# Cross-attention and quantized FFN: rows of scales among the weight pieces, code transfers each with a gate of their own, call orders rearranged

**Profiler page.** The page is one execution under the profiler, slowest core; times in us unless marked ns, Lnnn a source line. Parts: engine busy times, 40 slices in busy tenths (PEclk is TensorE's granted clock), DMA queues, the critical chain, the costliest instruction groups (busy, mean ns, idle before and its releaser), DMA issues.

```text
span 131.8 us, 2971 instructions; the slowest of 8 cores (125.0 to 131.8 us)
## 1 busy us (share of the span) xinstructions
PE 105.9 (80%) x1286; PEld 74.2 (56%) x1286; DVE 87.8 (67%) x133; ACT 52.5 (40%) x75; POOL 19.6 (15%) x29
## 2 busy tenths in 40 slices
PE   3993599899947999998009999999999895985470
PEld 3993389699847896898006455554344462532210
DVE  0027699998377986828201757966739679999862
ACT  3033434993496690259101603801300655641100
POOL 6007110000000000300000000000297059000040
PEclk9999779999999999999955999999999999999868
DMA  2999999969999489946996000000037801970026
GB/s 37 198 216 354 180 163 375 342 198 227 286 341 296 153 226 295 265 86 94 188 234 137 0 5 2 0 5 0 0 47 126 145 0 15 164 144 0 6 83 229
DMA packets 5772, 19.32 MB, mean 147 GB/s; under 512 B 640, under 2 KB 640, under 8 KB 5760
## 3 DMA queue, kind: packets, MB, share of 16 engines
q1 hardware_dynamic: 4896, 15.99, 44.3%
q0 software_dynamic: 864, 3.15, 13.2%
HBM read 21.23 MB, written 1.05 MB: 169 GB/s over the span
## 4 chain that ended last, share of the span: by engine, by line
issue 35%; DVE 24%; PE 17%; DMA 12%; POOL 7%; ACT 2%; SPq 0%; POOLq 0%
DMA x_res<-in_x 6%; DMA slot<-in_wq 6%; PE bank_l L379 5%; DVE wq_lo L758 4%; POOL wq_lo L1059 3%; PE bank_s L343 3%; DVE amax L862 3%; PE bank_s L505 3%; PE bank_s L354 2%; DVE xn L775 2%; DVE neg_max L802 2%; POOL rstd L1029 1%; PE bank_s L398 1%; POOL w_up_codes L1049 1%; DVE stats L763 1%
## 5 line engine op out<-in xcount | busy, mean ns | idle before, releaser
L379 PE MATMUL bank_l<-x_t_hi,wq_lo 128*128 128x128 f16 x128 | 22.1, 220 | 7.1 <-issue 7.1
L379 PE MATMUL bank_l<-x_t_hi,wq_hi 128*128 128x128 f16 x128 | 22.1, 220 | 0.6 <-DVE wq_lo L758 0.6
L379 PE MATMUL bank_l<-x_t_lo,wq_hi 128*128 128x128 f16 x128 | 22.0, 220 | 0.0
L461 PE MATMUL bank_l<-wo_hi,q_st 128*128 128x512 f16 x64 | 20.1, 380 | 0.0
L379 PEld LDWEIGHTS bank_l<-x_t_hi,wq_lo 128*128 128x128 f16 x128 | 12.6, 98 | 7.3 <-issue 7.3
L802 DVE TENSOR_REDUCE neg_max<-bank_s 128x4 f16<-128x512 f32 x16 | 9.9, 684 | 6.0 <-PE bank_s L398 6.0
L379 PEld LDWEIGHTS bank_l<-x_t_hi,wq_hi 128*128 128x128 f16 x128 | 12.5, 98 | 1.3 <-DVE wq_lo L758 0.7
L379 PEld LDWEIGHTS bank_l<-x_t_lo,wq_hi 128*128 128x128 f16 x128 | 12.6, 98 | 0.0
L636 ACT ACTIVATE probs<-bank_s 128x512 f32<-128x512 f32 x16 | 8.5, 602 | 9.9 <-PE bank_s L416 9.9
L461 PE MATMUL bank_l<-wo_lo,q_st 128*128 128x512 f16 x32 | 12.1, 379 | 0.0
L461 PEld LDWEIGHTS bank_l<-wo_hi,q_st 128*128 128x128 f16 x64 | 6.3, 98 | 8.8 <-issue 1.0
(11 more groups left out here) (130 smaller groups left out, 198.8 us busy)
## 6 DMA issues: line engine op xcount, KB each, us to landing
slot<-in_wq SPq DMA_DIRECT2D x8, 512.0 KB, 7.6
slot<-in_wo SPq DMA_DIRECT2D x8, 512.0 KB, 6.2
probs<-in_ctx_t SPq DMA_DIRECT2D x2, 512.0 KB, 9.8
x_res<-in_x SPq DMA_DIRECT2D x2, 512.0 KB, 9.5
slot<-in_wv SPq DMA_DIRECT2D x2, 512.0 KB, 13.4
slot<-in_wk SPq DMA_DIRECT2D x2, 512.0 KB, 14.2
w_gate_codes<-in_w_gate POOLq DMA_DIRECT2D x2, 512.0 KB, 16.7
w_up_codes<-in_w_up POOLq DMA_DIRECT2D x2, 512.0 KB, 5.8
```

Of the source, the lines that this page charges most:

```text
L379: ins = nc.tensor.matmul(work_bank("q", b, t)[:, j * P:(j + 1) * P], wq_v[a][:, REP * t + j, kc, :], x_t_v[m][:, kc, b, :], start=(kc == 0 ...
L461: ins = nc.tensor.matmul(work_bank("wo", b, n)[:, :], o_t(a, b, c // REP)[:, (c % REP) * P:(c % REP + 1) * P], wo_v[m][:, c, n * HALF:(n + ...
```

**Old kernel.**

| what | value |
|---|---|
| time, median of 3 | 134.23 us (133.81 to 135.79) |
| profiled execution, its own time | 133.62 us |
| span of the slowest core (5) | 131.8 us |
| spans of cores 0 to 7 | 131.1, 127.3, 127.6, 130.9, 125.0, 131.8, 128.9, 125.2 us |
| busy on core 5: TensorE, VectorE, ScalarE, GpSimd | 105.9, 87.8, 52.5, 19.6 us |
| DMA | 19.32 MB, mean 147 GB/s |

**Computes.**

```python
# x (16,128,1024), ctx (16,128,1024), Wq, Wo (1024,1024), Wk, Wv (1024,256), float32
h = layernorm(x)
q = (h @ Wq) as 32 heads of 32;  k = (ctx @ Wk), v = (ctx @ Wv) as 8 heads of 32, each repeated 4 times
x = x + (softmax(q k^T / sqrt(32)) v) @ Wo
def quant(a, inv): s = max(max|a*inv| / 127, 1e-8); return clip(round(a*inv / s), -127, 127), s
y = layernorm(x).astype(bfloat16)
qg, sg = quant(y, inv_gate);  qu, su = quant(y, inv_up)
gate = (qg @ w_gate.T) * sg * s_wgate;  up = (qu @ w_up.T) * su * s_wup      # w_* hold integer codes, FF = 512
inter = clip(silu(gate) * up, -10, 10).astype(bfloat16)
qi, si = quant(inter, inv_inter)
out = x + (qi @ w_down.T) * si * s_wdown
```

**Patch.** The calls of each engine are put into another order. x of the first sequence and the first piece are loaded ahead of the context; x of the second comes behind piece 3. Three rows are loaded behind piece 11, two behind piece 16, and one behind piece 19; the pieces of Wo come in the order 13, 15, 12, 17, 16, 14, 19, 18. Each of the six code transfers waits for its own value of `w_lo`, and they are issued as up, down, gate. What is computed stays the same.

```diff
-CODES_BEHIND = 17
+CODES_BEHIND = {(0, 0): 8, (0, 1): 10, (1, 0): 12, (1, 1): 14, (2, 0): 16, (2, 1): 18}
@@ sync
-            load_ctx(0)
             load_x(0)
             load_piece(0)
+            load_ctx(0)
             load_piece(1)
-            load_x(1)
             load_ctx(1)
             load_piece(2)
-            for n in range(3, NW):
-                load_piece(n)
+            load_piece(3)
+            load_x(1)
+            load_piece(4)
...
+            load_piece(11)
             load_row(0)
             load_row(1)
             load_row(2)
+            load_piece(13)
+            load_piece(15)
+            load_piece(12)
+            load_piece(17)
+            load_piece(16)
             load_row(3)
             load_row(4)
+            load_piece(14)
+            load_piece(19)
             load_row(5)
+            load_piece(18)
@@ tensor
             xt(0, 0)
+            xt(0, 1)
             v(1, 0)
-            xt(0, 1)
+            k(1, 0)
             k(0, 0)
-            k(1, 0)
             v(0, 0)
-            xt(1, 0)
-            xt(1, 1)
             v(0, 1)
             v(1, 1)
             k(0, 1)
             k(1, 1)
+            xt(1, 0)
+            xt(1, 1)
...
             q(0, 1, 1)
+            q(0, 1, 2)
+            q(0, 1, 3)
             s(0, 0)
-            q(0, 1, 2)
             q(1, 0, 0)
-            q(0, 1, 3)
+            q(1, 0, 1)
             st(0, 0)
-            q(1, 0, 1)
             q(1, 0, 2)
+            q(1, 0, 3)
             s(0, 1)
             pv(0, 0)
             den(0, 0)
-            q(1, 0, 3)
+            q(1, 1, 0)
             st(0, 1)
-            q(1, 1, 0)
             q(1, 1, 1)
...
@@ scalar
             weights_hi(12)
             weights_hi(13)
-            weights_hi(14)
-            weights_hi(15)
-            weights_hi(16)
             exp(0, 0)
...
             r_out(0, 0)
+            o_hi_(0, 0)
+            weights_hi(14)
+            weights_hi(15)
+            weights_hi(16)
+            q_hi_(1, 1)
             weights_hi(17)
-            weights_hi(18)
-            weights_hi(19)
-            o_hi_(0, 0)
-            q_hi_(1, 1)
...
@@ vector
             weights_lo(12)
-            weights_lo(13)
-            weights_lo(14)
-            weights_lo(15)
             q_lo_(0, 1)
             max_(0, 4)
...
-            weights_lo(16)
             recip(0, 0)
             q_lo_(1, 0)
+            weights_lo(13)
+            norm(0, 0)
             max_(1, 0)
...
@@ gpsimd
-                if (u, half) == (0, 0):
-                    pool.wait_ge(w_lo, CODES_BEHIND)
+                pool.wait_ge(w_lo, CODES_BEHIND[u, half])
...
             rstd1_(1)
+            load_codes(1, 0)
+            load_codes(1, 1)
+            load_codes(2, 0)
+            load_codes(2, 1)
             load_codes(0, 0)
             load_codes(0, 1)
             rstd2_(0)
-            load_codes(1, 0)
             xs_(0, 1)
             xs_(0, 0)
-            load_codes(1, 1)
             rstd2_(1)
             xs_(1, 1)
-            load_codes(2, 0)
-            load_codes(2, 1)
```

More of the change, by code:

```diff
@@ L307, in store @@
                 sp.dma_start(out[b][:, cols], x_res[b][:, cols]).then_inc(stored, 16)
-            load_ctx(0)
             load_x(0)
             load_piece(0)
+            load_ctx(0)
             load_piece(1)
-            load_x(1)
             load_ctx(1)
             load_piece(2)
-            for n in range(3, NW):
-                load_piece(n)
+            load_piece(3)
+            load_x(1)
+            load_piece(4)
+            load_piece(5)
+            load_piece(6)
+            load_piece(7)
+            load_piece(8)
+            load_piece(9)
+            load_piece(10)
+            load_piece(11)
             load_row(0)
@@ L552, in _ @@
             den(0, 1)
+            pv(0, 1)
             st(1, 0)
-            pv(0, 1)
             wo_(0, 0, 0)
+            rb(0, 1)
             s(1, 1)
+            den(1, 0)
+            pv(1, 0)
+            wo_(0, 0, 1)
             wo_(0, 1, 0)
-            rb(0, 1)
-            wo_(0, 0, 1)
-            den(1, 0)
+            wo_(0, 1, 1)
             st(1, 1)
-            wo_(0, 1, 1)
             rb(1, 0)
-            pv(1, 0)
-            den(1, 1)
             wo_(0, 1, 2)
             wo_(0, 0, 2)
+            den(1, 1)
             wo_(0, 0, 3)
             wo_(0, 1, 3)
+            pv(1, 1)
             rb(1, 1)
-            pv(1, 1)
             wo_(1, 1, 0)
@@ L672, in _ @@
             weights_hi(0)
+            weights_hi(1)
             x_hi_(0, 0)
-            weights_hi(1)
             x_hi_(0, 1)
@@ L677, in _ @@
             weights_hi(2)
-            x_hi_(1, 0)
-            x_hi_(1, 1)
             weights_hi(3)
@@ L684, in _ @@
             weights_hi(7)
-            k_hi_(0)
-            v_out(1)
             weights_hi(8)
             weights_hi(9)
-            k_hi_(1)
             weights_hi(10)
             weights_hi(11)
+            k_hi_(0)
+            k_hi_(1)
             v_out(0)
+            x_hi_(1, 0)
+            x_hi_(1, 1)
             q_hi_(0, 0)
+            v_out(1)
             weights_hi(12)
             weights_hi(13)
-            weights_hi(14)
-            weights_hi(15)
-            weights_hi(16)
             exp(0, 0)
@@ L703, in _ @@
             exp(0, 3)
+            q_hi_(1, 0)
             exp(0, 4)
@@ L706, in _ @@
             exp(0, 6)
-            q_hi_(1, 0)
             exp(0, 7)
             r_out(0, 0)
+            o_hi_(0, 0)
[3 more added lines that the diff above has]
+            q_hi_(1, 1)
             weights_hi(17)
-            weights_hi(18)
-            weights_hi(19)
-            o_hi_(0, 0)
-            q_hi_(1, 1)
             exp(1, 0)
@@ L720, in _ @@
             o_hi_(0, 1)
+            weights_hi(18)
+            weights_hi(19)
             exp(1, 4)
@@ L731, in _ @@
             qt(0, 0, 0)
+            qt(0, 1, 0)
             qt(0, 0, 1)
-            qt(0, 1, 0)
             qt(0, 1, 1)
@@ L931, in _ @@
             weights_lo(1)
-            ln1_stats(1)
             x_lo_(0, 0)
             x_lo_(0, 1)
-            ln1_apply(1)
             c_lo_(1)
             weights_lo(2)
-            x_lo_(1, 0)
-            x_lo_(1, 1)
             weights_lo(3)
+            ln1_stats(1)
+            ln1_apply(1)
             weights_lo(4)
@@ L944, in _ @@
             weights_lo(7)
-            k_lo_(0)
             weights_lo(8)
-            k_lo_(1)
             weights_lo(9)
@@ L950, in _ @@
             weights_lo(11)
+            k_lo_(0)
+            k_lo_(1)
             q_lo_(0, 0)
+            x_lo_(1, 0)
+            x_lo_(1, 1)
             max_(0, 0)
@@ L970, in _ @@
             max_(1, 2)
+            o_lo_(0, 0)
             max_(1, 3)
-            norm(0, 0)
-            o_lo_(0, 0)
+            weights_lo(14)
+            weights_lo(15)
             recip(0, 1)
             q_lo_(1, 1)
-            weights_lo(17)
+            weights_lo(16)
+            norm(0, 1)
+            o_lo_(0, 1)
             max_(1, 4)
@@ L980, in _ @@
             max_(1, 7)
-            norm(0, 1)
-            o_lo_(0, 1)
             recip(1, 0)
+            weights_lo(17)
             weights_lo(18)
             weights_lo(19)
-            recip(1, 1)
             norm(1, 0)
             o_lo_(1, 0)
+            recip(1, 1)
             resid_(0, 0)
+            resid_(0, 1)
             ln2_half(0, 0)
-            resid_(0, 1)
             ln2_half(0, 1)
+            ln2_stats(0)
             norm(1, 1)
-            ln2_stats(0)
             ln2_apply(0)
```

**Effect.** New time over old: 1.038, so slower.

| kernel | median | ratio to the kernel before, 95% interval |
|---|---|---|
| before | 134.49 us (10 runs) | |
| changed | 139.97 us (10 runs, 136.36 to 143.91) | 1.038 [1.028, 1.048] |

The change makes the kernel slower by 3.8%; its fastest execution (136.36 us) is behind the slowest of the kernel before (135.79 us). The profiled execution of the changed kernel took 137.89 us, and its cores' spans are 130.9, 130.7, 129.5, 130.6, 136.1, 132.3, 134.0 and 135.4 us.

A forecast was written before the change was run, and what follows sets the result against it. TensorE was taken as busiest up to about 80 us, then one long vector chain; only waits could move. 134.2 - 6.5 (hole) - 0.5 (start) + 1.3 (rows ahead of pieces) = 128.5 us, range 124.5 to 132.5 us.

The forecast's parts named there:

- The hole at 60 to 70 us: Core 5's query products, line 379: TensorE's 7.1 us stop is an instruction load behind bulk traffic; 5 to 7 us go.
- The start: Start of the loads: x, said to land last at 9.07 us, is now first in the queue; up to 1 us gained.
- The price of the rows ahead of the pieces: Slow rows now ahead of pieces 13, 15 and 12, needed before first exponentials and second query tile: 1 to 2 us lost.
- The way to the other side: DMA engines full longer, piece 12 holds engines 4 us, instruction load caught 6 us: about 137 us; chance of slower 0.06.
- the 7 us that were predicted: Whole kernel: the forecast's gains, 6.5 us from the hole and 0.5 us at the start, before the 1.3 us loss.
- The codes: Code transfers spread from count 12 to 18 instead of a burst of two, part of the 5 to 7 us hole gain.

**Why the prediction was wrong.**

**Main cause of the measured outcome.** The three rows of scales that were moved behind the last Wq piece lie ahead of the Wo pieces in SyncE's queue, and piece 12, which ScalarE's list takes ahead of the first exponentials, lands 12.2 to 15.6 us after its request. ScalarE waits for it for 11.5 us on core 5 of the changed kernel, where the profile shows ScalarE busy for 0.00 of the 10 us from 40 to 50 us, and the first exponentials start there at 53.35 us instead of 46.83; over the eight cores they start 6.1 us later on average. With the rows put behind all pieces and the pieces in natural order, all else left changed, the kernel took 0.928 of the time before, against 1.038 for the change as a whole. With the rows in the changed places and only the pieces in natural order it took 1.013 (interval 0.999 to 1.027). So with the pieces in natural order, moving the rows last takes 8% off, the largest single effect in these runs.

The wait for piece 12 is not the whole of it. With pieces 12 and 13 ahead of the rows the wait shrank to 1.8 us at most, but the kernel still took 1.018: TensorE's waits for instructions rose to 4.0 to 8.1 us by core, and the last pieces still came late. The parts don't add up, either. With the pieces in the changed order and the codes spread, moving the rows last gave only 5 us (139.97 us to 134.57), and then the order of the pieces was worth 7 (134.57 to 127.84).

**The hole at 60 to 70 us: the cause right, the gain too large.** The prediction said that TensorE's unexplained stop of 7.1 us is an instruction load behind bulk traffic, and that 5 to 7 us of it would go. The longest such stop went from 1.4 to 7.1 us, by core, to at most 2.6 us. But there are now more of them: in sum they fell from 4.5 to 2.9 us on the average core, from 7.1 to 4.2 us on core 5, and nowhere by more than 3.7 us. What it is, is well supported. The stop of 7.10 us in the kernel before ends at 69.37 us, behind a 0.02 MB packet on the instruction queue at 67.0 to 67.5 us, and another of 5.78 us, in a kernel with pieces 12 and 13 ahead of the rows, ends at 61.92 us behind one at 59.0 to 59.5 us. The Trainium skill (Runtime: NRT & Kernel Launch, section Instruction fetch mechanics) says that an engine's instructions come in blocks of 16 KiB through a DMA queue of its own. By that rule, the trace agrees in the queue and in the packet's size. The same section of the Trainium skill calls the cost of a block mostly hidden. Here each core had ten such packets and at most three stops of over 0.6 us, and the longest was 7.1 us, with the DMA share at 0.96. The measurement decides. That the data traffic delays the block is argued from where the stops fell, not shown.

**The start: no gain.** Up to 1 us was expected from x being loaded first, as x "landed last". It had not: on core 5 of the kernel before, ScalarE could begin the first weight piece only at 11.51 us, after x at 9.07 us. With the change x is there sooner (its statistics start at 4.11 us), but the first context half is there later (ScalarE's copy starts at 12.01 us instead of 6.99), and the first products of context and weights start at 16.48 us instead of 15.36. Over the eight cores, ScalarE reaches the last Wq piece at 36.4 us on average, 36.7 before.

**The price of the rows ahead of the pieces: the step that failed.** It was put at 1 to 2 us, without a working. The wait that it names is there, at the very place that it names, but it is 7.4 to 12.3 us long on the eight cores. Three things were left out of that term. First, the rows are slow to pass. These are the packets of core 5 of the kernel before from 60 to 64 us, when hardly anything but rows was in SyncE's queue, and from 50 to 56 us, with pieces in it:

```profile
DMA packets 232, 0.44 MB, mean 109 GB/s; under 512 B 24, under 2 KB 24, under 8 KB 232
...
q1 hardware_dynamic: 232, 0.44, 87.8%
...
DMA packets 470, 1.69 MB, mean 282 GB/s; under 512 B 53, under 2 KB 53, under 8 KB 469
...
q1 hardware_dynamic: 469, 1.68, 96.4%
```

The three rows are 1.31 MB (512, 512 and 256 KB), which by these two rates is an estimated 12 us, against 4.6 us for pieces of that size. Second, piece 12 stands behind 13 and 15, and on core 4 the request for 15 waits for a low half that is done only at 38.3 us. Third, the delay comes twice: the last pieces are late too, and ScalarE waits 4.8 us more for them on core 5. The Trainium skill (DMA: Bandwidth & Descriptors, section Queues, rings and completion order) has the descriptors of one queue taken up in the order of the ring on each DMA engine. By that rule the trace agrees: on core 4 the third row lands at 44.1 us, and piece 12, requested behind it, at 50.9 us.

**No idle time to hide it.** The prediction did not say what would cover the delay. TensorE had query products of the second sequence until 50 us (9.02 of 10 us busy on core 5), but they were used up before the exponentials could start; then it was busy for 4.54 us of the next 10, at a mean granted clock of 0.66 (1.00 is the level of 2.4 GHz, 0.50 that of 1.2), against 10.00 us at 1.00 before.

**The way to the other side.** The prediction gave a slower outcome, about 137 us, a small chance: piece 12 holding up the engines by 4 us and an instruction load caught for 6 us. The first half is what happened, with 7.4 to 12.3 us; the second is not, as no stop was longer than 2.6 us.

**The gain that was there.** With the loads of the Wo pieces and rows and the code transfers all as before, the changed start and call orders alone took 0.9265 of the time before (0.919 to 0.934). That gain of about 10 us is more than the 7 us that were predicted, and the placement of rows, pieces and codes turned it into a loss of 5. Part of it is the hole: TensorE's waits for an instruction block between 12 and 95 us are 0.4 us there on every core. The prediction expected this from moving the rows and codes; here they stand where the kernel before has them. What each of the reordered calls gives was not taken apart.

**The codes.** The prediction counted their spreading as part of the gain. It gives nothing when the rows come last and the pieces in order (0.928 and 0.9265). It costs where something else is late: 139.97 against 134.84 us in the changed kernel, and 134.57 against 127.2 us with rows last and pieces in the changed order, where on the slowest core of the profiled execution the last row took 24.6 us to land and GpSimd waited 8.5 us for it.

**What to carry to other kernels.**

A load that is needed late must not stand in an in-order queue ahead of one that is needed early, however small it looks: price it by the rate that such loads reached in the trace (here 109 GB/s for rows broadcast to all partitions, 282 with pieces), not by its bytes. Then look up where the consuming engine's list takes the delayed piece, since everything behind that call waits with it. A wait called "issue" on TensorE can be an instruction block that is held up by data traffic: look for a packet on the instruction queue 2 to 3 us before its end. That thinner traffic at that moment avoids the stop is argued from where the stops fell, not shown by a run of its own.

**What the hardware showed that was not expected.**

- TensorE stopped for up to 7.10 us for instructions, and six such stops of 0.65 to 7.10 us ended 1.7 to 2.9 us after the start of a 0.02 MB packet on the instruction queue. In all kernels the stops of over 0.6 us stand at the same five places of its list, 125 to 127 matmuls apart.
- Rows broadcast to all partitions moved at 109 GB/s with the DMA engines 87.8% busy, plain traffic with pieces in it at 282 GB/s with 96.4%.
- The stop moved with the traffic: up to 7.1 us in the query products before, 5.8 us in the scores with pieces 12 and 13 ahead of the rows, and at most 0.4 us in the query products with the tail of the loads and the codes as before, where the DMA share of core 5 from 50 to 60 us was 0.16. But it was also at most 0.8 us with the rows last, the pieces in order and the codes spread, where the share was 0.81 and 0.88 from 60 to 70 us on two cores.
